# An audio tower on one core: stores and pads moved ahead at the changes of input set, and another work order with three output banks in the last three convolution rounds

## The chip, the cores and the metric

The kernel runs on one core of a Trainium2 chip (trn2). The metric is the device time of one execution in microseconds (us); the time of a version is the median of its runs.

## The reference

64 clips of 10240 samples go through four strided convolutions, each followed by a normalisation over the 128 channels and a ReLU; then a small MLP gives each time step an importance, and the importances pool 128 steps to 64. Attention and routed experts follow.

```python
h = relu(_cnorm(_conv(x, conv0_w, conv0_b, 5, 3), n0_w, n0_b))
h = relu(_cnorm(_conv(h, conv1_w, conv1_b, 4, 2), n1_w, n1_b))
h = relu(_cnorm(_conv(h, conv2_w, conv2_b, 2, 1), n2_w, n2_b))
h = relu(_cnorm(_conv(h, conv3_w, conv3_b, 2, 1), n3_w, n3_b))
f = jnp.transpose(h, (0, 2, 1))
z = gelu(f @ mlp_w1 + mlp_b1)
z = gelu(z @ mlp_w2 + mlp_b2)
imp = sigmoid((z @ mlp_w3 + mlp_b3)[..., 0]) + TEMP
```

Every product of fp32 numbers is done as three matmuls over rounded parts (high by high, high by low, low by high), so each operand has a high part and a low part.

## The kernel before, in words

**Engines and order.** Each engine has its own program, written out in rounds `g` = 0 to 18. Nothing but semaphores ties them together, and each engine works strictly in its written order. Round `g` runs conv1 of the four clips 4g to 4g+3 (rounds 0 to 15), conv3 of group g-2 and conv2 of group g-1. Work of the MLP is a chain of small steps ("pieces", generators called `ahead_steps`); `pull(ahead_steps, n)` puts the next n of them into an engine's program. On TensorE a step is three matmuls. Rounds 15, 16 and 17 are the last three with convolutions: few are left, and MLP pieces fill the rest.

**A round.** TensorE (PE): the four conv1 of 24 matmuls each with the single matmuls of conv0 for the next clip between them, then conv3 (12) and two conv2 (12 each). ScalarE (ACT) takes each sum out of PSUM (`centre`: a copy to `Y` and a square to `sq`, counted by `y_done`), VectorE (DVE) normalises (`normalise`, into `N`), ACT applies ReLU (`relu`, into `AF`), and DVE splits into high and low parts (`split`), which the next level's convolution waits for (`al_done`). The variances of a round are summed by PE (`variances`), inverted by DVE, rooted on ACT (`batch_roots`, which needs a function table other than Gelu's), stored to DRAM and read back spread over the partitions (`wide`, into `RB`). GpSimd (POOL) fills the border columns (`borders0` for conv1, `borders` for the others) and issues the loads of the conv0 rows (`load`).

**Input sets.** conv0's rows are made for 16 clips at a time, 11 rows of 256 KB per set, on DVE, ACT and POOL (`scale`, `high`, `low`) in rounds 2, 3, 6, 7, 10, 11. SP stores them to DRAM (`store`), and `load` of clip 16, 32 or 48 waits until all 11 have landed (`rows_stored`). That load stands at the head of `borders0` of clip 14, 30 or 46, in rounds 3, 7 and 11: the changes of set. A small transposition on PE (`turn`) for the next set's variances stands inside conv1.

**Banks.** The sums of conv1, conv2 and conv3 alternate between PSUM banks 2 and 3 (`conv_bank_of`, `left_before`); conv0 has banks 0, 1, 5 and 6, the MLP sums banks 0, 1 and 7, the logits bank 2.

## Time and profile before

| | |
|---|---|
| median of 3 runs | 1132.22 us (1130.19 to 1132.94) |
| the profiled execution | 1133.09 us; span of its instructions 1131.3 us |
| PE busy | 1025.9 us, 91% of the span |
| DVE, ACT, POOL busy | 65%, 55%, 30% |
| granted TensorE clock, mean | 0.969 of full |

The span is cut into rounds of about 37 to 47 us up to 703 us, the three last convolution rounds up to about 774 us, the MLP to about 960 us and the attention and experts to the end.

### The profile page before, as it was taken

What the parts mean: (1) busy time and instruction counts of PE and PEld (TensorE: products, weight loads), DVE (VectorE), ACT (ScalarE), POOL (GpSimd) and SP (SyncE); (2) the same over time, 40 slices, a digit from 0 to 9 for tenths busy, and PEclk for the clock granted to TensorE, in tenths of its full rate; (3) what the DMA queues carried; (4) which work ended last, traced back from release to release, by engine and by line L of the source; (5) the groups of instructions that cost most, each with busy time, mean ns of one, the idle gap of its engine ahead of it and who ended that gap; (6) DMA issues with size and microseconds to landing.
All of it is one profiled execution on the core that took longest, in us unless ns stands there. A gap on an engine that the chain in (4) does not pass through costs nothing.

```text
span 1131.3 us, 16086 instructions
## 1 busy us (share of the span) xinstructions
PE 1025.9 (91%) x5066; PEld 792.8 (70%) x5066; DVE 733.7 (65%) x1637; ACT 616.8 (55%) x1163; POOL 343.9 (30%) x764
## 2 busy tenths in 40 slices
PE   4299997999997999997999998899999999899998
PEld 3177765777765777765777776657777777678886
DVE  5657674677774677774677577663533646499983
ACT  2254564665664665663666566654434434467665
POOL 1522152222252222252233222100300503187841
PEclk9599998999998999998999999999999999999998
DMA  2512244223244133243323321203000000123222
GB/s 65 154 34 73 54 130 123 59 75 95 57 136 124 52 82 92 52 135 109 102 78 96 85 67 38 66 29 108 1 1 1 1 1 1 30 62 81 77 75 59
DMA packets 63203, 78.09 MB, mean 69 GB/s; under 512 B 16795, under 2 KB 45502, under 8 KB 60622
## 3 DMA queue, kind: packets, MB, share of 16 engines
q1 hardware_dynamic: 57474, 59.63, 17.9%
q0 software_dynamic: 5120, 17.31, 6.2%
q8 instruction: 41, 0.67, 0.3%
q14 instruction: 44, 0.36, 0.1%
q10 hardware_dynamic: 524, 0.12, 0.1%
HBM read 54.51 MB, written 13.93 MB: 60 GB/s over the span
## 4 chain that ended last, share of the span: by engine, by line
PE 61%; DVE 16%; issue 7%; ACT 6%; DMA 4%; POOL 3%; SPq 1%; ACTq 0%; DVEq 0%; POOLq 0%
PE bank L1026 21%; PE bank L1432 17%; PE bank L1051 7%; PE bank L1008 4%; DVE A L867 3%; DVE N L848 3%; PE bank L1076 2%; ACT AF L669 2%; PE bank L1884 2%; DMA scratch<-S 2%; PE bank L993 1%; PE bank L1445 1%; DVE ps L795 1%; DVE A L838 1%; DVE A L869 1%
## 5 line engine op out<-in xcount | busy, mean ns | idle before, releaser
L1026 PE MATMUL bank<-A,wc 128*128 128x512 f32 x1536 | 414.5, 405 | 23.9 <-POOL A L563 22.0
L1026 PEld LDWEIGHTS bank<-A,wc 128*128 128x128 f32 x1536 | 290.8, 192 | 103.6 <-POOL A L563 24.2
L838 DVE SCALAR_TENSOR_TENSOR A<-bank,A 128x512 fp32r<-128x512 f32 x256 | 171.3, 684 | 148.6 <-ACT A L637 146.9
L637 ACT ACTIVATE A<-bank 128x512 fp32r<-128x512 f32 x256 | 149.6, 597 | 128.1 <-PE bank L1008 124.9
L1432 PE MATMUL bank<-A,R 128*128 128x512 f32 x768 | 183.3, 392 | 3.8 <-ACT Y L1346 2.6
L1432 PEld LDWEIGHTS bank<-A,R 128*128 128x128 f32 x768 | 143.4, 188 | 40.0 <-ACT Y L1346 4.7
L1051 PE MATMUL bank<-A,wc 128*128 128x512 f32 x576 | 153.7, 402 | 16.1 <-DVE A L869 12.0
L1051 PEld LDWEIGHTS bank<-A,wc 128*128 128x128 f32 x576 | 105.9, 188 | 51.0 <-DVE A L869 23.1
L1008 PE MATMUL bank<-R,W 128*128 128x512 f32 x256 | 101.7, 402 | 24.2 <-DMA R<-scratch 24.2
L648 ACT ACTIVATE Y<-bank,bc 128x512 f32<-128x512 f32 x112 | 76.8, 686 | 81.1 <-PE bank L1026 58.0
L550 POOL DMA_DIRECT2D R<-scratch x64 | 34.2, 535 | 259.8 <-PE bank L1008 226.0
L1346 ACT ACTIVATE Y<-bank,cols 128x512 f32<-128x512 f32 x64 | 44.0, 688 | 110.2 <-PE bank L1432 110.1
L669 ACT ACTIVATE AF<-N,cols 128x512 f32<-128x512 f32 x96 | 78.4, 851 | 32.3 <-DVE N L848 32.3
L1390 DVE CAST A<-sq 128x512 fp32r<-128x512 f32 x64 | 32.9, 515 | 95.1 <-ACT sq L1346 94.9
L572 POOL CAST A<-A 128x2 fp32r<-128x2 f32 (+1 forms) x96 | 34.8, 362 | 188.2 <-DVE A L869 188.2
L848 DVE TENSOR_TENSOR N<-RB,Y 128x512 f32<-128x512 f32 x112 | 74.1, 685 | 19.6 <-DMA RB<-roots 19.6
L650 ACT ACTIVATE sq<-bank,bc 128x512 f32<-128x512 f32 x112 | 76.4, 683 | 0.0
L1008 PEld LDWEIGHTS bank<-R,W 128*128 128x128 f32 x256 | 49.3, 193 | 35.9 <-issue 24.5
L1561 POOL TENSOR_TENSOR sd<-sd,power 128x4 f32<-128x4 f32 (+1 forms) x48 | 45.9, 956 | 87.7 <-DVE sd L1675 87.7
L869 DVE TENSOR_TENSOR A<-AF,A 128x512 fp32r<-128x512 f32 x96 | 66.6, 693 | 3.3
L945 DVE RECIPROCAL iv<-vs 128x128 f32<-128x128 f32 x72 | 64.9, 929 | 0.6
L563 POOL CAST A<-A 128x2 fp32r<-128x2 f32 x256 | 52.8, 254 | 33.4 <-issue 25.4
(150 smaller groups left out, 1298.4 us busy)
## 6 DMA issues: line engine op xcount, KB each, us to landing
RB<-roots SPq DMA_DIRECT2D x112, 256.0 KB, 3.8
scratch<-S SPq DMA_DIRECT2D x44, 256.0 KB, 2.9
R<-scratch POOLq DMA_DIRECT2D x64, 176.0 KB, 3.3
GW<-wx SPq DMA_DIRECT2D x64, 129.0 KB, 2.2
R<-scratch POOLq DMA_DIRECT2D x64, 88.0 KB, 3.7
xs<-in_xpad SPq DMA_DIRECT2D x4, 642.5 KB, 6.5
wx<-in_wr SPq DMA_DIRECT2D x1, 2064.0 KB
out<-O SPq DMA_DIRECT2D x16, 128.0 KB, 2.2
```

The lines of the kernel that those rows point to most:

```text
L637: nc.scalar.activation(A0[:, slot, 0, r, 1:T1 + 1], P0[r][:, :], ACT.Relu).then_inc(h0_high, 1)
L648: nc.scalar.activation(sums_of(par, tile), src[:, :], ACT.Identity, bias=bias)
L650: nc.scalar.activation(squares_of(par, tile), src[:, :], ACT.Square, bias=bias).then_inc(y_done, 1)
L669: nc.scalar.activation(dst, src, ACT.Relu, scale=cols[:, CG + level - 1:CG + level], bias=cols[:, CN + level - 1:CN + level]).then_inc(rel ...
L838: nc.vector.scalar_tensor_tensor(A0[:, slot, 1, r, 1:T1 + 1], P0[r][:, :], 0.0, A0[:, slot, 0, r, 1:T1 + 1].bitcast(F32), ALU.max, ALU.sub ...
L848: nc.vector.tensor_tensor(N[:, slot, :], RB[:, at % NWIDE, :], sums_of(1 - par, tile), ALU.mult)\
L869: nc.vector.tensor_tensor(lo, src, hi.bitcast(F32), ALU.subtract).then_inc(al_done, 1)
L945: nc.vector.reciprocal(iv[:, c], vs[:, c]).then_inc(iv_done, 1)
L1008: nc.tensor.matmul(P0[r][:, :], W0[:, :], R[:, slot, :].rearrange("p (e r q) -> p r e q", e=CHUNKS, r=4)[:, r], start=True, stop=True)\
L1026: mm = nc.tensor.matmul(conv_bank(g, s)[:, :], wc1[:, w, tap, :], A0[:, s % 2, x, r, o:o + T1], start=(n == 0), stop=(n == 23))
L1051: mm = nc.tensor.matmul(dst[:, :], wc23[:, wp, first + tap, :], buf[:, x, psi, cl, o:o + w], start=(n == 0), stop=(n == 11))
L1432: mm = nc.tensor.matmul(bank[z_bank(n)][:, :], lhs, rhs, start=(kc == 0 and at == 0), stop=(kc == depth - 1 and at == 2))
```

## The change

Five edits. (1) In the rounds that end a set SP issues the last three row stores ahead of the first three wide reads. (2) `borders0` of clips 14, 30 and 46 fills its pads ahead of the load of the next set's first clip. (3) `turn` in the fourth conv1 stands after matmul 22 instead of 14. (4) In the last three convolution rounds conv2 and conv3 use banks 5, 6 and 3 in turn. (5) In those rounds the high parts of the second MLP layer's weights are made by POOL instead of ACT, PE, DVE and ACT pull other numbers of MLP pieces, and ACT works in another order.

```diff
             rows(0)
             if has(g, "batch"):
                 roots_stored(g)
+            rows(1)
             wides(0, 3)
-            rows(1)
...
-            if clip + RSLOTS < B:
+            first = (clip + RSLOTS) % SET == 0
+            if clip + RSLOTS < B and not first:
                 load(clip + RSLOTS)
...  the four pad copies
+            if clip + RSLOTS < B and first:
+                load(clip + RSLOTS)
...  gpsimd, step(): after the last borders0 of round 15
+            if has(g, "conv1") and not has(g, "next"):
+                pool.wait_ge(mlp_in, 32)
+                pool.wait_ge(conv0_done, B * 4)
+                for k in range(KC):
+                    nc.gpsimd.tensor_copy(W2[:, 0, k, :], raw2[:, k, :]).then_inc(s.w2_high, 1)
...  scalar, step(): round 15, then 16, then 17
-                    order = relus[:4] + centres[:1] + ahead[:2] + relus[4:5] + ahead[2:3] + relus[5:6] + ahead[3:] + relus[6:] \
-                        + [gelu_ahead] + centres[1:2] + [gelu_ahead] + centres[2:3] + [gelu_ahead] + centres[3:] + [gelu_ahead]
+                    order = relus[:4] + centres[:1] + relus[4:6] + [gelu_ahead] * 2 + centres[1:2] + relus[6:] + [gelu_ahead] \
+                        + centres[2:3] + [gelu_ahead] + centres[3:]
-                order = [gelu_ahead] * 3 + relus[:5] + [gelu_ahead] + relus[5:] + centres + [gelu_ahead]
+                order = [gelu_ahead] * 4 + relus[:2] + [gelu_ahead] + relus[2:] + [gelu_ahead] + centres
-                order = [gelu_ahead] * 3 + relus[:2] + [gelu_ahead] + relus[2:] + centres + [gelu_ahead]
+                order = [gelu_ahead] * 4 + relus[:2] + [gelu_ahead] + relus[2:] + centres
...  vector, step(): ahead of the norms, and at the round's end
-                pull(ahead_steps, 3)
+                pull(ahead_steps, 6 if g < LAST else 3)
-                pull(ahead_steps, 5)
+                pull(ahead_steps, 5 if conv1 else 2)
...  tensor
-                    f[14] = lambda: turn(step_at(g, s))
+                    f[14 if s < 3 else 22] = lambda: turn(step_at(g, s))
-                pull(ahead_steps, 15 if g == NG else 14)
+                pull(ahead_steps, 20 if g == NG else 18)
...
+FIRST_WIDE = convs_before(NG - 1) + GS
 def conv_bank_of(g, n):
-    return 2 + (convs_before(g) + n) % 2
+    at = convs_before(g) + n
+    return 2 + at % 2 if at < FIRST_WIDE else (5, 6, 3)[(at - FIRST_WIDE) % 3]
```

GpSimd in round 3, the first change of set, before: row parts (`S`), the load of clip 16 (22 rows, then 11), the pads of clip 14 (`CAST A<-A`), the load of clip 17, the pads of clip 15.

```order
L538 TENSOR_TENSOR S<-ps,S 128x256 x3
L550 DMA R<-scratch 22x2048
L551 DMA R<-scratch 11x2048
L563 CAST A<-A 128x2 x4
L550 DMA R<-scratch 22x2048
L551 DMA R<-scratch 11x2048
L563 CAST A<-A 128x2 x4
```

The same place of the changed kernel:

```order
L538 TENSOR_TENSOR S<-ps,S 128x256 x3
L564 CAST A<-A 128x2 x4
L550 DMA R<-scratch 22x2048
L551 DMA R<-scratch 11x2048
L550 DMA R<-scratch 22x2048
L551 DMA R<-scratch 11x2048
L564 CAST A<-A 128x2 x4
```

The pads of clip 14 went ahead of the load that waits for the rows; the pads of clip 15 still stand behind it.

ScalarE at the end of round 15, before: the centre of the last conv1 (`Y`, `sq` from `bank,bc`), weight parts (`R<-raw`), ReLUs (`AF`, `F`), and the four first Gelus (`sq<-bank,cols`) with the centres of conv3 and the two conv2 between them.

```order
L648 ACTIVATE Y<-bank,bc 128x512
L650 ACTIVATE sq<-bank,bc 128x512
L676 ACTIVATE R<-raw 128x512 x2
L669 ACTIVATE AF<-N,cols 128x512
L676 ACTIVATE R<-raw 128x512
L669 ACTIVATE AF<-N,cols 128x512
L676 ACTIVATE R<-raw 128x512
L669 ACTIVATE F<-N,cols 128x512
L1346 ACT_TABLE_LOAD
L1346 ACTIVATE sq<-bank,cols 128x512
L648 ACTIVATE Y<-bank,bc 128x512
L650 ACTIVATE sq<-bank,bc 128x512
```

The same place of the changed kernel:

```order
L656 ACTIVATE Y<-bank,bc 128x512
L658 ACTIVATE sq<-bank,bc 128x512
L677 ACTIVATE AF<-N,cols 128x512 x2
L1345 ACT_TABLE_LOAD
L1345 ACTIVATE sq<-bank,cols 128x512 x2
L656 ACTIVATE Y<-bank,bc 128x512
L658 ACTIVATE sq<-bank,bc 128x512
L677 ACTIVATE F<-N,cols 128x512
L1345 ACTIVATE sq<-bank,cols 128x512
L656 ACTIVATE Y<-bank,bc 128x512
L658 ACTIVATE sq<-bank,bc 128x512
```

The weight parts are gone, and two Gelus now stand ahead of the centre of conv3 where one stood.

TensorE from the end of round 15's conv1 to round 16's convolutions, before: MLP pieces read `Fp`, `wc,W` or `A,R`; convolutions are `A,wc`; `sq,selV` is the sum of variances.

```order
L1432 MATMUL bank<-Fp,W 128x512 x6
L1051 MATMUL bank<-A,wc 128x512 x24
L1432 MATMUL bank<-Fp,W 128x512 x3
L1051 MATMUL bank<-A,wc 128x512 x12
L1432 MATMUL bank<-Fp,W 128x512 x3
L1076 MATMUL bank<-sq,selV 32x512 x7
L1432 MATMUL bank<-A,R 128x512 x12
L1432 MATMUL bank<-wc,W 128x512 x6
L1432 MATMUL bank<-A,R 128x512 x12
L1432 MATMUL bank<-wc,W 128x512 x6
L1432 MATMUL bank<-A,R 128x512 x21
L1051 MATMUL bank<-A,wc 128x512 x12
```

The same place of the changed kernel:

```order
L1431 MATMUL bank<-Fp,W 128x512 x9
L1052 MATMUL bank<-A,wc 128x512 x24
L1431 MATMUL bank<-Fp,W 128x512 x3
L1052 MATMUL bank<-A,wc 128x512 x12
L1077 MATMUL bank<-sq,selV 32x512 x7
L1431 MATMUL bank<-A,R 128x512 x12
L1431 MATMUL bank<-wc,W 128x512 x6
L1431 MATMUL bank<-A,R 128x512 x12
L1431 MATMUL bank<-wc,W 128x512 x6
L1431 MATMUL bank<-A,R 128x512 x36
L1444 MATMUL bank<-Y,cols 1x512 x4
L1052 MATMUL bank<-A,wc 128x512 x36
```

No piece stands between the last conv2 and the variances any more, and 15 more matmuls and the first logits stand ahead of round 16's conv3.

## Rows read from the trace of the kernel before

**Rows 1.** PE's waits over the whole span: total, times, longest (us)

```profile
PE bank L1026 <- POOL A L563: 22.0, 3, 7.4
PE bank L983 <- DVE var L783: 8.7, 5, 1.7
```

**Rows 2.** Timeline of round 3: start, length, operation [idle before, releaser]

```profile
172.91 2.37 POOL L538 TENSOR_TENSOR S<-ps,S 128x256 fp32r<-128x256 f32 x3 [2.02 <-ACT S L621]
174.76 1.04 SPq L483 DMA_DIRECT2D roots<-rs  x2
...
176.98 1.28 SPq L492 DMA_DIRECT2D RB<-roots  x3
...
178.31 1.56 SPq L478 DMA_DIRECT2D scratch<-S  x3
...
185.12 0.55 POOL L550 DMA_DIRECT2D R<-scratch  x1 [9.84 <-DMA scratch<-S]
...
186.16 0.56 POOL L563 CAST A<-A 128x2 fp32r<-128x2 f32 x4
...
186.76 2.07 PE L1026 MATMUL bank<-A,wc 128*128 128x512 f32 x4 [7.40 <-POOL A L563]
...
189.06 8.66 PE L1026 MATMUL bank<-A,wc 128*128 128x512 f32 x32
...
190.54 1.28 DVE L848 TENSOR_TENSOR N<-RB,Y 128x512 f32<-128x512 f32 x2
```

**Rows 3.** Timeline of round 3: its second conv2 begins

```profile
204.77 1.44 PE L1051 MATMUL bank<-A,wc 128*128 128x512 f32 x5 [0.41 <-DVE A L869]
```

**Rows 4.** Busy by stretch; the column before the last two is the clock

```profile
186.00:188.00 2.00, 1.24 (x3) 1.05 (x4) 0.00 (x0) 0.00 (x0) 0.71 (x5) 0.50 0.58 146
```

**Rows 5.** Timeline of round 15: the same 32 matmuls at full clock

```profile
680.10 7.59 PE L1026 MATMUL bank<-A,wc 128*128 128x512 f32 x32
```

**Rows 6.** Timeline of round 6 (no change of set), DVE

```profile
314.64 1.28 DVE L848 TENSOR_TENSOR N<-RB,Y 128x512 f32<-128x512 f32 x2
```

**Rows 7.** Timeline of round 6: its second conv2 begins

```profile
327.78 3.07 PE L1051 MATMUL bank<-A,wc 128*128 128x512 f32 x12 [0.39 <-DVE A L869]
```

**Rows 8.** Timeline of round 4: the turn, and the second conv2

```profile
236.82 0.42 PE L983 MATMUL bank<-ident,xs 128*85 128x128 f32 x2 [1.75 <-DVE var L783]
...
246.74 2.64 PEld L1051 LDWEIGHTS bank<-A,wc 128*128 128x128 f32 x12 [0.47 <-DVE A L869]
```

**Rows 9.** Costliest groups: line, operation, count, busy, mean ns

```profile
L648 ACT ACTIVATE Y<-bank,bc 128x512 f32<-128x512 f32 x112 | 76.8, 686 | 81.1 <-PE bank L1026 58.0
L1346 ACT ACTIVATE Y<-bank,cols 128x512 f32<-128x512 f32 x64 | 44.0, 688 | 110.2 <-PE bank L1432 110.1
L669 ACT ACTIVATE AF<-N,cols 128x512 f32<-128x512 f32 x96 | 78.4, 851 | 32.3 <-DVE N L848 32.3
```

**Rows 10.** Timeline of round 15's end and of round 16

```profile
699.06 0.69 ACT L1346 ACTIVATE sq<-bank,cols 128x512 f32<-128x512 f32 x1 [1.10 <-DVE A L1392]
...
702.95 1.92 PE L1076 MATMUL bank<-sq,selV 128*32 128x512 f32 x14 [1.10 <-ACT sq L650]
...
721.99 3.08 PE L1051 MATMUL bank<-A,wc 128*128 128x512 f32 x12 [2.84 <-DVE A L869]
...
735.11 1.06 PE L1076 MATMUL bank<-sq,selV 128*32 128x512 f32 x6
```

**Rows 11.** Timeline of rounds 17 and 18

```profile
752.96 3.08 PE L1051 MATMUL bank<-A,wc 128*128 128x512 f32 x12 [1.79 <-DVE A L869]
...
757.39 1.04 PE L1076 MATMUL bank<-sq,selV 128*32 128x512 f32 x2
...
774.12 3.03 PE L1432 MATMUL bank<-A,R 128*128 128x512 f32 x12 [0.69 <-DVE A L1392]
```

**Rows 12.** GpSimd by form: count, busy, mean ns, idle before

```profile
L1247 POOL TENSOR_SCALAR cs_less_n<-cs_less_n 128x520 f32<-128x520 f32 x16 | 12.4, 778 | 1.4
```

**Rows 13.** The line that makes rows on DVE: ns min/median/max

```profile
L795 DVE TENSOR_TENSOR ps<-xs,rstd x40: 587/677/1168, 29.0 to 512.7; 128x256 f32<-128x256 f32 x40
```

More of the change, by code:

```diff
@@ L670, in relu @@
                                  bias=cols[:, CN + level - 1:CN + level]).then_inc(relu_done, 1)
-        def w2_high_part(k):
-            if k == 0:
-                act.wait_ge(mlp_in, 32)
-                act.wait_ge(conv0_done, (B - 1) * 4)
-            nc.scalar.activation(W2[:, 0, k, :], raw2[:, k, :], ACT.Copy).then_inc(s.w2_high, 1)
         def gelu_ahead():
@@ L719, in step @@
             if conv1:
-                ahead = [lambda r=r: relu0(g * 4 + 4, 0, r) for r in range(4)] if has(g, "next") else \
-                    [lambda k=k: w2_high_part(k) for k in range(KC)]
+                ahead = [lambda r=r: relu0(g * 4 + 4, 0, r) for r in range(4)] if has(g, "next") else []
             if conv1:
@@ L1130, in step @@
             elif conv1_on:
-                pull(ahead_steps, 2)
+                pull(ahead_steps, 3)
                 conv3(g, {})
@@ L1135, in step @@
                 conv2(g, 1, {})
-                pull(ahead_steps, 1)
             elif g == NG:
@@ L1139, in step @@
                 conv3(g, {})
-                pull(ahead_steps, 1)
                 conv2(g, 0, {})
@@ L1440, in logits @@
             if i == 0:
-                pe.wait_ge(y_done, convs_before(NG + 1))
+                pe.wait_ge(y_done, FIRST_WIDE)
             until(pe, logit_rows, i)
@@ L1966 @@
 BORDER_TAPS = ((1, 0), (1, 1), (0, 2), (0, 3))
+FIRST_WIDE = convs_before(NG - 1) + GS
 def conv_bank_of(g, n):
-    return 2 + (convs_before(g) + n) % 2
+    at = convs_before(g) + n
+    return 2 + at % 2 if at < FIRST_WIDE else (5, 6, 3)[(at - FIRST_WIDE) % 3]
 def left_before(g, n):
-    return max(convs_before(g) + n - 1, 0)
+    at = convs_before(g) + n
+    if at < FIRST_WIDE:
+        return max(at - 1, 0)
+    return (0, 0, at - 3)[at - FIRST_WIDE] if at < FIRST_WIDE + 3 else at - 2
 SET_GROUPS = SET // GS
```

## The prediction

> **What bounds the kernel now.** I read the page first, then PE's waits, then the timelines of the places they point to. PE is busy 91% of the span, so the other engines matter only where PE stands still. Its waits show two causes that the change addresses. Three times, at the changes of set, it waited for pads of `borders0`, 22.0 us in all, and five times for the variance before a `turn`, 8.7 us [rows 1]. The third place is the last three convolution rounds, where the waits have many causes.
>
> At a change of set the timeline names the whole chain [rows 2]. PE stopped 7.40 us before 186.76, at 179.36, at the middle of clip 14's conv1. The pads it needed stood on GpSimd behind the load of clip 16, and that load waited 9.84 us for the last three row stores, which SP had issued from 178.31 on, behind the roots and three wide reads. So a pad that needed nothing from the next set waited for it. The stall costs more than its length: the granted clock was 0.50 of full, which is 1.2 GHz, when PE resumed [rows 4], and four matmuls took 2.07 us, where full clock gives 0.95 (32 in 7.59 us, 0.237 each [rows 5]); the next 32 took 8.66 instead of 7.59. That is 2.2 us more, so 9.6 us a change of set and 29 us for the three.
>
> **Edits 1 and 2, changes of set.** GpSimd ends its row parts at 172.91 + 2.37 = 175.3 and four pads take 0.56 [rows 2]. Their data are ready: the first 12 matmuls of this conv1 need all four low parts of clip 14, and PE had run them by 179.36. The stall is gone. What is late next? DVE's normalisation comes behind the low part of clip 15's last conv0 row. Before, this conv0 followed four matmuls behind the stall, at 188.8, and the normalisation began at 190.54, 1.7 later [rows 2]. Now the four matmuls end at 180.3 and it begins at 182.0. From there to the second conv2 the kernel before took 204.77 - 190.54 = 14.2 us [rows 2, 3], with the slow clock holding back ScalarE's centre; in round 6 it took 327.78 - 314.64 = 13.1 [rows 6, 7]. So this conv2 begins at 195.1 instead of 204.77, 9.7 sooner. PE by itself would be there after 65 matmuls, 179.4 + 15.4 = 194.8, so this chain of DVE sets the end by a little.
>
> Two things could take some of it back. Clip 15's pads still stand behind the waiting load. SP is done with the roots at 175.8; three row issues of 0.52 each end by 177.4 [rows 2]. Before, GpSimd began its load 5.3 us after the last of the three was issued (179.87 to 185.12), with 768 KB of wide reads ahead of the rows in the queue. Even at 5.3 us the load begins at 182.7. Two loads of 1.05 us each and the pads of 0.56 end at 185.4, and PE wants them at 182.5 + 12 x 0.237 = 185.3. Without the reads ahead I expect the rows 2 us sooner. And the wide reads themselves are issued 0.4 later and lie behind the 768 KB of rows, while the normalisation wants the first of them at 182.0. I take off 0.3 a time for that: 9.4 x 3 = **28.2 us**. Bounds: 29 from above, and 5 a time (15) from below if the rows still land late and pads or reads hold PE back.
>
> **Edit 3, turn.** It stands 8 matmuls later, 1.9 us, and the wait was 1.75 [rows 8], so the wait itself goes, and the transposition comes at the same moment as before. But the second conv2 of that round already waited for DVE's split (0.47 on the weight load [rows 8]), and DVE's chain hardly starts sooner: only the centre of the last conv1 is earlier, which frees about 0.3 us on ScalarE. I count 0.3 x 5 = **1.4 us**; bounds 0 and 8.7.
>
> **Edits 4 and 5, last rounds.** Round 15 first. Three banks remove the wait of the second conv2 for ScalarE, and ScalarE loses four weight parts. But the two first Gelus now stand ahead of the centre of conv3, and the second one writes the same buffer as the first: it has to wait until DVE has split it. That is why it waited 1.10 us for DVE, until 699.06, in the kernel before, too [rows 10], and DVE was working without a pause towards it, so it comes at about 698.8 at best. Before, the centre of conv3 was done by then; now it, a ReLU, a Gelu, a centre, a Gelu and a centre are all behind it. In busy times that is three Gelus of 0.69, three centres of 1.37 (copy and square) and one ReLU of 0.85 [rows 9], 7.0, less about 0.1 for each of seven overlaps: 6.3 us. The variances come at 705.1 instead of 702.95 [rows 10].
>
> The weight parts are now on GpSimd, right behind clip 63's pads (about 683.1), while DVE does the first splits. No row shows a 128x512 copy there; the nearest is a one-input operation of 128x520, 0.78 us [rows 12], so I take 0.8 each, 3.2 in all (from below 0.3, from above 1.4 each). The price is on DVE: its row operation takes 0.59 us alone and up to 1.17 beside GpSimd's [rows 13], half speed. About 1.3 us of DVE's splits fall there, and everything up to the second Gelu shifts: variances at 706.4, 3.4 late. The Trainium skill, SBUF — State Buffer, Who interferes with whom, says that a DVE instruction with two SBUF inputs and a GpSimd instruction that reads SBUF block each other fully for the whole instruction. By that rule DVE could lose the entire 3.2 us and the variances come at 708.3; the row shows a slowdown of two, which blocking in turns would also give, and I stay with the row.
>
> PE meanwhile ends its last conv2 at about 699.1 and has nothing before the variances, since the piece between them was moved ahead. It waits about 7 us where it waited 1.10 [rows 10]. After the 7.40 us stall the clock was at half [rows 4]; I expect the same here, 2.2 us more. Together round 15 costs 3.4 + 2.2 = 5.6.
>
> Round 16: before, variances to variances was 735.11 - 702.95 = 32.2 us, with a wait of 2.84 before conv3 [rows 10]. Four more steps and the logits now fill it: 12 matmuls and about 1.0. PE arrives at conv3 20.7 us after the variances, the splits after 19.0 (721.99 - 702.95). It loses 1.7 there, gains the waits behind, and the length is 31.1: 1.1 less. Round 17 was 757.39 - 735.11 = 22.3 [rows 10, 11]. Here PE has 22 steps ahead of conv3, and one of them, the first-layer piece for the fourth group, needs a split of features that DVE does only after the round's norms. I place that split at 17.8 us after the variances, when PE has stood before it since 15.1 (1.1 of variances, 54 matmuls, the logits and one wait of 0.5 for a Gelu, by my count), then 2.8 of pieces, conv3 (3.1) and 1.4: 24.9, so 2.6 more. Round 18, to the point where PE needs the next splits, was 774.12 - 757.39 = 16.7 [rows 11]; the square root comes sooner because fewer Gelus stand ahead of it: 14.4, 2.3 less. In sum rounds 16 to 18 give back 0.8. All the MLP work behind is the same, and PE is at it without a pause. Last rounds: 5.6 - 0.8 = **4.8 us longer**, of which I take 4.2, since some of DVE's lag meets ScalarE's slack.
>
> **Sum.** -28.2 - 1.4 + 4.2 = -25.4. The profiled execution was 1133.09 us at a span of 1131.3, so 1107.7 us; it lay 0.9 above the median 1132.22. Against the median: **1107 us**.
>
> **Rivals.** (a) The last rounds get shorter, as more pieces fill them: for it, PE waited 2.84, 1.10, 1.79 and 0.69 there [rows 10, 11]; against it, the chain through DVE and ScalarE is as long as before. Removing these 6.4 instead of adding 4.2 gives 1132.2 - 28.2 - 1.4 - 6.4 = 1096; half of it 1099. (b) The stall at the set only moves, to clip 15's pads or to the first wide reads, and 5 us a time remain of the gain: 1132.2 - 15 - 1.4 + 4.2 = 1120. For it, the load still precedes those pads, and 2.7 us of margin hang on the landing. (c) Slower: the clock that falls in round 15's new wait stays at half, because PE keeps meeting waits up to 774. Each us at half clock costs half a us of matmul time. The gain of 29.6 less 2.6 for the late variances is used up after 54 us at half clock; from 706 to 774 would be 68 us, 34 lost, 1139. Against it, PE works nearly without a pause from the variances on. (d) The edits do nothing, because another semaphore holds clip 14's conv1 as long: 1132. The profile names the pads as releaser three times [rows 1], which speaks against it. (e) DVE is held for the whole of each copy on GpSimd: variances at 708.3, 1.9 us more than I sum up, 1109. It lies inside the forecast's own range and has 0.15 of its chance. The rule of the Trainium skill's SBUF — State Buffer, Who interferes with whom, named above, would make it so.
>
> **How the numbers follow.** Forecast 0.57, (a) 0.21, (b) 0.16, (c) 0.03, (d) 0.03. The forecast's own range is 1103 to 1112. The range of 8 in 10 takes in the nearer half of (a) and a part of (b): 1099 to 1116. A measurement of this kernel can tell about 0.3%, 3.4 us, from no change. Faster 0.95 (forecast, a, b), same 0.02, slower 0.03.
>
> **What would show it.** At the changes of set no wait for pads above 1 us, clock 1.00, the second conv2 near 195, and the row stores landing before 183. The turn without a wait, but 1 to 1.7 us more before the second conv2. In round 15 the second Gelu waiting for DVE ahead of conv3's centre, PE waiting 5 to 8 us for the variances, the clock at half after it. Wrong would be: rounds 15 to 18 shorter than before, waits on DMA or pads in rounds 3, 7 and 11, or a change of more than 2 us in the MLP and the attention.

## The result and the profile after

The changed kernel took 1115.35 us (median of 4 runs, 1113.35 to 1117.57) against 1132.58 us for the kernel before in the same session. The ratio is 0.9857 (95% interval 0.984 to 0.9875): 1.4% faster, by 16 us where 25 had been forecast. The time forecast was 1107 us, with 8 times in 10 between 1099 and 1116; the median lies at its upper end, and 1132.22 times the measured ratio is 1116.03, just outside.

The profiled execution took 1117.57 us at a span of 1115.8; before it was a span of 1131.3. The 15.5 us between the spans can be laid out by stretch, since the variances of each round are a mark that both traces have. From the last of the marks, the PE piece at 774.12 before [rows 11] and at 758.58 after, both have 357.2 us to go. That these two are equal is partly luck. The first 12 matmuls of that piece took 5.49 us after and 3.03 before [rows 11], because the clock had fallen, and near the end it was at half in the kernel before alone (0.50 from 1118 to 1122), which cost about as much. The rounds left out of the table last as long as before. Lines of the changed file stand one to ten higher or lower than before: conv1 is L1027, conv2 and conv3 L1052, variances L1077, the MLP pieces L1431, ReLU L677, GpSimd's pads L564.

| stretch | before, us | after, us | change | forecast |
|---|---|---|---|---|
| start to the variances of round 2 | 124.63 | 122.25 | -2.4 | turn: -1.4 in all |
| round 3, change of set | 47.07 | 42.50 | -4.6 | -9.4 |
| round 7, change of set | 47.35 | 42.96 | -4.4 | -9.4 |
| round 11, change of set | 47.40 | 37.75 | -9.65 | -9.4 |
| the four rounds 4, 5, 8, 9, each | 41.97 | 41.60 | -0.37 | see above |
| round 15 | 40.17 | 42.99 | +2.8 | +3.4 |
| round 16 | 32.16 | 33.48 | +1.3 | -1.1 +2.2 (clock) |
| round 17 | 22.28 | 27.50 | +5.2 | +2.6 |
| round 18, to the piece | 16.73 | 14.31 | -2.4 | -2.3 |

PE's waits over the whole span after the change: who waited, for whom, us in total, times, longest. They answer to [rows 1].

```profile
PE bank L1009 <- DMA R<-scratch: 27.2, 3, 24.0
PE bank L1052 <- DVE A L870: 17.7, 20, 2.8
PE bank L1077 <- ACT sq L658: 6.8, 1, 6.8
...
PE bank L1431 <- ACT sq L1345: 3.5, 3, 2.6
PE bank L1431 <- DVE A L1391: 3.4, 1, 3.4
PE bank L1431 <- DVE wc L1381: 3.2, 1, 3.2
```

Both waits of [rows 1], 22.0 us for pads and 8.7 for the turn, are gone from the list. New are one of 6.8 us for ScalarE before the variances of round 15, 3.4 and 3.2 for splits, and two short ones for conv0 rows (27.2 less the 24.0 at the start); one of them, 1.09 us, stands in the timeline of round 3 below.

Timeline of round 3 after the change, the columns as in [rows 2]: start, length, engine, operation, idle time before and its releaser.

```profile
173.49 1.50 SPq L478 DMA_DIRECT2D scratch<-S  x3
...
174.31 0.56 POOL L564 CAST A<-A 128x2 fp32r<-128x2 f32 x4 [1.39 <-issue]
...
175.09 1.63 SPq L492 DMA_DIRECT2D RB<-roots  x3
...
176.76 0.62 SPq L461 DMA_DIRECT2D xs<-in_xpad  x1
...
178.02 7.59 PE L1027 MATMUL bank<-A,wc 128*128 128x512 f32 x32
178.08 0.55 POOL L550 DMA_DIRECT2D R<-scratch  x1 [3.22 <-DMA scratch<-S]
...
179.79 1.35 DVE L849 TENSOR_TENSOR N<-RB,Y 128x512 f32<-128x512 f32 x2 [0.25 <-DMA RB<-roots]
...
180.12 1.31 POOL L564 CAST A<-A 128x2 fp32r<-128x2 f32 x4
180.54 10.05 SPq L492 DMA_DIRECT2D RB<-roots  x4
...
187.63 0.50 PE L1009 MATMUL bank<-R,W 128*128 128x512 f32 x1 [1.09 <-DMA R<-scratch]
...
189.56 0.69 DVE L849 TENSOR_TENSOR N<-RB,Y 128x512 f32<-128x512 f32 x1 [4.64 <-DMA RB<-roots]
...
193.04 0.98 PE L1052 MATMUL bank<-A,wc 128*128 128x512 f32 x3 [2.81 <-DVE A L870]
...
196.64 4.29 PE L1052 MATMUL bank<-A,wc 128*128 128x512 f32 x16
```

What the prediction said of the pads is there: clip 14's are filled at 174.31, the rows land by 178.08 (before 185.12), clip 15's pads start at 180.12, and the 32 matmuls that had taken 8.66 us [rows 2] take 7.59 at 178.02. But DVE's fourth normalisation stands 4.64 us, until 189.56, for a wide read. This read is the first of the four that SP issued from 180.54 on, when DVE's first normalisation had freed a slot of `RB`. The chain of work that ended last, in this stretch (start, length, what), gives its time in flight:

```profile
175.09 4.68 DMA RB<-roots
...
180.54 8.99 DMA RB<-roots
```

Nine microseconds for 256 KB, where the first took 4.68. PE then waits 2.81 us for the split, and its clock falls again. Busy time by stretch, with the clock before the last two columns:

```profile
192.00:194.00 2.00, 0.96 (x4) 0.82 (x5) 1.94 (x4) 2.00 (x5) 1.19 (x3) 1.00 0.18 62
194.00:196.00 2.00, 2.00 (x7) 1.58 (x6) 1.99 (x4) 1.98 (x5) 0.33 (x3) 0.52 0.02 4
196.00:198.00 2.00, 2.00 (x7) 1.53 (x7) 1.97 (x4) 1.73 (x3) 0.75 (x3) 0.63 0.00 0
```

The second conv2 is the last 12 of the 16 matmuls in the row at 196.64, which ends at 200.93; at 3.07 us for 12 it begins at 197.9, where it was 204.77 before [rows 3]. Of these 6.9 us the changed kernel had 2.3 before the round began, so 4.6 are the round's own, of 9.4 forecast. In round 7 DVE's wait is 5.87 us. In round 11, in which SP loads no next input set, the same normalisation waits only this long:

```profile
515.62 0.69 DVE L849 TENSOR_TENSOR N<-RB,Y 128x512 f32<-128x512 f32 x1 [0.75 <-DMA RB<-roots]
```

and that round gained 9.65. The last rounds of the changed kernel, on PE, and ScalarE's wait ahead of the second Gelu, to be read against [rows 10, 11]:

```profile
676.98 0.69 ACT L1345 ACTIVATE sq<-bank,cols 128x512 f32<-128x512 f32 x1 [4.49 <-DVE A L1391]
...
683.29 3.64 PE L1077 MATMUL bank<-sq,selV 128*32 128x512 f32 x14 [6.82 <-ACT sq L658]
686.86 4.03 PE L1431 MATMUL bank<-A,R 128*128 128x512 f32 x12
...
706.38 9.03 PE L1052 MATMUL bank<-A,wc 128*128 128x512 f32 x36
...
716.77 1.06 PE L1077 MATMUL bank<-sq,selV 128*32 128x512 f32 x6
...
735.49 1.84 PE L1431 MATMUL bank<-wc,W 128*128 128x512 f32 x6 [3.21 <-DVE wc L1381]
737.13 2.76 PE L1431 MATMUL bank<-A,R 128*128 128x512 f32 x6
739.69 3.22 PE L1052 MATMUL bank<-A,wc 128*128 128x512 f32 x12
...
744.27 1.05 PE L1077 MATMUL bank<-sq,selV 128*32 128x512 f32 x2
...
758.58 3.78 PE L1431 MATMUL bank<-A,R 128*128 128x512 f32 x8 [3.38 <-DVE A L1391]
```

Conv3 and both conv2 of round 16 run as 36 matmuls without a pause, where 2.84, 0.57 and 1.28 us of waits stood before. The price stands at both sides: 6.82 ahead of the variances at 683.29, behind which 14 sums take 3.64 us where they took 1.92 [rows 10], and 3.21 and 3.38 in rounds 17 and 18.

### The profile page after: what moved, and what is told of

The parts are those of the page before. It is cut to its first block, busy times and chain, and to the rows that moved or that the text cites. A ratio compares the mean times of both kernels' runs of the same rounds, so it can differ in the third digit from the quotient of the medians.

```text
span 1115.8 us, 16084 instructions
## 1 busy us (share of the span) xinstructions
PE 1023.8 (92%) x5066; PEld 790.7 (71%) x5066; DVE 732.6 (66%) x1637; ACT 612.9 (55%) x1159; POOL 343.5 (31%) x768
## 4 chain that ended last, share of the span: by engine, by line
PE 61%; DVE 17%; issue 6%; DMA 6%; ACT 5%; POOL 3%; SPq 1%; ACTq 0%; DVEq 0%; POOLq 0%
PE bank L1027 22%; PE bank L1431 18%; PE bank L1052 6%; DMA RB<-roots 4%; PE bank L1009 3%; DVE N L849 3%; PE bank L1077 2%; DVE A L868 2%; PE bank L1883 2%; PE bank L994 2%; DVE A L839 1%; DVE ps L796 1%; PE bank L1444 1%; ACT AF L677 1%; DVE A L870 1%
## 5 line engine op out<-in xcount | busy, mean ns | idle before, releaser
L1027 PE MATMUL bank<-A,wc 128*128 128x512 f32 x1536 | 407.0, 399 | 1.8 <-DVE A L839 1.8
L1027 PEld LDWEIGHTS bank<-A,wc 128*128 128x128 f32 x1536 | 286.2, 189 | 78.8 <-issue 15.5
L1431 PE MATMUL bank<-A,R 128*128 128x512 f32 x768 | 187.7, 400 | 7.5 <-ACT sq L1345 3.5
L1431 PEld LDWEIGHTS bank<-A,R 128*128 128x128 f32 x768 | 146.7, 192 | 44.9 <-ACT sq L1345 5.6
L1052 PE MATMUL bank<-A,wc 128*128 128x512 f32 x576 | 156.0, 407 | 17.7 <-DVE A L870 17.7
L1052 PEld LDWEIGHTS bank<-A,wc 128*128 128x128 f32 x576 | 107.8, 191 | 53.4 <-DVE A L870 28.6
L1009 PE MATMUL bank<-R,W 128*128 128x512 f32 x256 | 101.7, 402 | 27.2 <-DMA R<-scratch 27.2
L677 ACT ACTIVATE AF<-N,cols 128x512 f32<-128x512 f32 x96 | 78.8, 852 | 39.9 <-DVE N L849 39.9
L564 POOL CAST A<-A 128x2 fp32r<-128x2 f32 x256 | 51.9, 249 | 37.2 <-issue 29.2
```

Of the source, the lines that this page charges most:

```text
L677: nc.scalar.activation(dst, src, ACT.Relu, scale=cols[:, CG + level - 1:CG + level], bias=cols[:, CN + level - 1:CN + level]).then_inc(rel ...
L1009: nc.tensor.matmul(P0[r][:, :], W0[:, :], R[:, slot, :].rearrange("p (e r q) -> p r e q", e=CHUNKS, r=4)[:, r], start=True, stop=True)\
L1027: mm = nc.tensor.matmul(conv_bank(g, s)[:, :], wc1[:, w, tap, :], A0[:, s % 2, x, r, o:o + T1], start=(n == 0), stop=(n == 23))
L1052: mm = nc.tensor.matmul(dst[:, :], wc23[:, wp, first + tap, :], buf[:, x, psi, cl, o:o + w], start=(n == 0), stop=(n == 11))
L1431: mm = nc.tensor.matmul(bank[z_bank(n)][:, :], lhs, rhs, start=(kc == 0 and at == 0), stop=(kc == depth - 1 and at == 2))
```

## The experiments

Twelve kernels, in four sessions; each session has its own runs of the kernel before, so the ratios compare across sessions better than the times. For the last rounds the traces have a sharper mark than the whole time: the piece of round 18 in the last line above, which waits for a split and behind which all kernels do the same work. It is called the last mark here.

| run | built on | median us (range) | ratio to before (95%) |
|---|---|---|---|
| changed kernel | | 1115.35 (1113.35 to 1117.57) | 0.9857 (0.984 to 0.9875) |
| e1_x_last | changed | 1104.92 (1104.22 to 1106.64) | 0.9773 (0.9757 to 0.979) |
| e2_sets_turn | before | 1107.59 (1106.62 to 1109.43) | 0.9795 (0.9778 to 0.9811) |
| e3_pads_only | before | 1114.33 (1112.15 to 1115.71) | 0.9846 (0.9829 to 0.9862) |
| e4_rows_only | before | 1116.73 (1113.65 to 1118.32) | 0.9878 (0.9862 to 0.9895) |
| e5_old_end | before | 1099.84 (1099.34 to 1101.29) | 0.9726 (0.9709 to 0.9742) |
| e6_banks_only | e5 | 1101.10 (1100.40 to 1103.56) | 0.9740 (0.9721 to 0.9759) |
| e7_centre_first | e1 | 1103.00 (1101.54 to 1105.34) | 0.9752 (0.9731 to 0.9773) |
| e8_conv3_first | e1 | 1104.29 (1103.07 to 1106.01) | 0.9763 (0.9744 to 0.9781) |
| e9_round17 | e1 | 1104.40 (1102.08 to 1105.60) | 0.9751 (0.9737 to 0.9764) |
| e10_round17_centre | e7, e9 | 1098.85 (1096.49 to 1103.21) | 0.9693 (0.968 to 0.9706) |
| e11_more16 | e5 | 1115.06 (1113.77 to 1115.77) | 0.9842 (0.9829 to 0.9855) |
| e12_less16 | e10 | 1104.15 (1102.65 to 1106.65) | 0.9764 (0.9749 to 0.9779) |

### e1: is it the input load in SP's queue?

```diff
             wides(0, 3)
-            if g % SET_GROUPS == SET_GROUPS - 1 and set_at(g) + 1 < NSETS:
-                load_x(set_at(g) + 1)
             rows(2)
             wides(3, 5)
             rows(3)
             wides(5, 7)
             rows(4)
+            if g % SET_GROUPS == SET_GROUPS - 1 and set_at(g) + 1 < NSETS:
+                load_x(set_at(g) + 1)
```

> The changed kernel with one move: in rounds 3 and 7 SP issues the load of the next input set (642 KB, L461) behind all wide reads of the round, not between the third and the fourth. My theory: the fourth wide read, issued at 180.54 and landed 9.0 us later, stands behind this load in SP's queue; in round 11, which has no such load, it took 5.1 us. Then DVE's waits for the fourth wide read in rounds 3 and 7 (4.64 and 5.87 us) fall below 1.5 us, as the 0.75 of round 11, the rounds 3 and 7 last 37.4 to 37.8 us from variances to variances instead of 42.5 and 43.0, and the time falls by 10 us, from 1115.4 to 1105. Rival: what delays the fourth wide read is the sum of transfers (row stores and the reads of conv0 rows that GpSimd issues 7 us sooner than before). Then it keeps at least 3 of its 4 to 6 us of wait and the time stays within 1112 to 1116. Second rival: the input set lands too late for the turns of rounds 4 and 8 and PE waits there; 1108 to 1112.

Measured: 1104.92 us, rounds 3 and 7 last 37.31 and 37.28 us. SP's issues and DVE's fourth normalisation in round 3 of this kernel:

```profile
174.89 11.13 SPq L492 DMA_DIRECT2D RB<-roots  x7
...
184.98 0.69 DVE L849 TENSOR_TENSOR N<-RB,Y 128x512 f32<-128x512 f32 x1 [0.26 <-DMA RB<-roots]
...
186.06 0.62 SPq L461 DMA_DIRECT2D xs<-in_xpad  x1
...
192.47 3.08 PE L1052 MATMUL bank<-A,wc 128*128 128x512 f32 x12 [0.40 <-DVE A L870]
```

The wide reads of this round took 3.2 to 5.0 us from issue to landing where they took 3.0 to 9.0. The row stores and GpSimd's reads of rows are issued where they were, and the wait is gone: the input load was the cause and the sum of the other transfers was not. The second conv2 begins at 192.47. The prediction had 195.1, from a round that began as in the kernel before, and this one began 2.5 us sooner: 192.6. So DVE's chain had been worked out rightly, for a kernel without this load. The Trainium skill, DMA: Bandwidth & Descriptors, Queues, rings and completion order, says that all copies of SP share one row of rings and that on each DMA engine descriptors are taken in ring order. The 8.99 us behind the load and the 5.0 without it agree. But order in SP's queue is not all of it. GpSimd's reads of rows, in another queue, took 7.1 to 9.7 us to land in round 3 of the changed kernel and 3.5 to 5.1 here, so the load also held up transfers that did not stand behind it, and PE's 1.09 us of wait for rows went with it. Which share of the 4.64 us is order and which is the sharing of the DMA engines no run here separates: e1 took the load out of both at once.

### e2, e3, e4: the edits of the change of set apart

e2 is the kernel before with edits 1 to 3, e3 has edit 2 alone, e4 edit 1 alone; their diffs are the corresponding hunks of the change.

> The kernel before with edits 1, 2 and 3 (stores, pads, turn), and its last three convolution rounds as they were. My theory: the traces give 22.5 us gained up to the variances of round 14 and 6.9 us lost behind them, and the parts do not touch each other: 1132.6 - 22.5 = 1110 in the profiled span's terms less 0.5 of scatter at the start, so about 1109 to 1110. Rival: the last rounds cost only what I had forecast, 4.2, and the rest is scatter between profiled executions: 1111 to 1112. Second rival: the new last rounds cost nothing, since their waits come back elsewhere: 1115.

Measured: 1107.59, 7.8 us less than the changed kernel and 1.5 to 2.5 less than I had written, of which 1.5 come from the kernel before, which took 1131.12 beside these runs where I had started from 1132.6. From the variances of round 14 to the end e2 takes 469.1 us (636.83 to 1105.9) and the changed kernel 475.5 (640.30 to 1115.8): 6.4 us for the last rounds, close to my 6.9. The two profiled executions lie 9.9 us apart, more than the medians, and nearly all the rest of that, 3.4 us, is in rounds 3, 7 and 11, which in this execution last 40.74, 41.78 and 37.29 where the same instructions took 42.50, 42.96 and 37.75: how long the read behind the load stays in flight differs from execution to execution (DVE waits 3.72 us in round 3 here, 4.64 there). Both rivals, 1111 and more, fell.

> The kernel before with edit 2 alone: the pads of clips 14, 30 and 46 ahead of the load that waits for the row stores; the stores stay behind three wide reads. My theory: PE's wait for these pads goes, but the load begins at 184 to 185 as before, and clip 15's pads behind it come at 187, some 2 us after PE wants them; and the fourth wide read stands behind the input load, which here is issued 3 us later than in the changed kernel. The rounds 3, 7 and 11 gain 3, 3 and 7 us: 1132.6 - 13 = 1119 or 1120. Rival: the pads alone were the stall and the order of stores does nothing: 1132.6 - 18.6 = 1114, with waits for pads under 0.5 us.

Measured: 1114.33. The time is the rival's and the mechanism mine, so neither had it right. PE still waits 10.2 us for pads in three places. Round 3 of this kernel:

```profile
184.70 0.55 POOL L550 DMA_DIRECT2D R<-scratch  x1 [7.83 <-DMA scratch<-S]
...
187.38 4.58 PE L1029 MATMUL bank<-A,wc 128*128 128x512 f32 x12 [2.56 <-POOL A L564]
188.68 0.69 DVE L851 TENSOR_TENSOR N<-RB,Y 128x512 f32<-128x512 f32 x1 [1.76 <-DMA RB<-roots]
```

The load begins at 184.7, clip 15's pads come 2.56 us late, as expected. What I had added twice is the wide read: it flies while PE stands for the pads anyway, and only 1.76 us of it show. Rounds 3, 7 and 11 gained 6.2, 3.9 and 5.9 (47.07 to 40.90 and so on) instead of 3, 3 and 7.

> The kernel before with edit 1 alone: the last three row stores ahead of the first three wide reads; the load still ahead of clip 14's pads. In the changed kernel the load began at 178.1, 3 us behind the last store. My theory: it does so here too, about 178 to 180, the pads come at 180 to 181.5, and of PE's 7.4 us of wait 1 to 2.2 are left; DVE waits for the fourth wide read as in the changed kernel. Gain 14 to 16 us, 1117 to 1119. Rival: the rows do not land sooner, or the load behind them is held by something else: 1130 to 1132, waits for pads of over 6 us.

Measured: 1116.73, PE's three waits for pads are 8.1 us in all. Round 3:

```profile
178.79 0.55 POOL L550 DMA_DIRECT2D R<-scratch  x1 [5.15 <-DMA scratch<-S]
...
180.43 1.19 PE L1026 MATMUL bank<-A,wc 128*128 128x512 f32 x4 [2.68 <-POOL A L563]
```

The stores alone bring the load from 185.12 to 178.79, of which 1.6 us are the earlier begin of this round. So each edit alone is worth 14 to 17 us, and the two together about 20 (e2's 23.5 less the turn's 3.3): both shorten the same wait, so most of what one gains the other would have gained too.

### e5, e6: what the new last rounds cost

e5 is e2 with the late input load of e1. e6 adds edit 4 alone, the three banks.

> The kernel with edits 1, 2 and 3, the input load behind the wide reads as in e1_x_last, and the last three convolution rounds of the kernel before (no edits 4 and 5). My theory: the new last rounds cost 5 to 7 us whatever happens at the changes of set, so 1104.9 - 6 = 1099 (1098 to 1100). Rival: part of the cost seen in the last rounds was scatter or is given back behind them: 1102 to 1105.

> As e5_old_end, with edit 4 alone added: banks 5, 6 and 3 for the conv2 and conv3 sums from the last conv2 and conv3 of round 15 on. In the kernel before the second conv2 of round 15 waited 2.67 us for ScalarE to free a bank. My theory: that wait goes, but the variances behind it wait for ScalarE's centres, which come as before, so the gain is 0 to 1 us: 1098 to 1100 as e5_old_end. Rival: the bank wait was on the path, 2 to 3 us come off. Second rival: without the new work order it makes another wait, for the logits' bank 2, and is slower by 1 to 2.

Measured: e5 1099.84, that is 5.1 less than e1, which differs by edits 4 and 5 alone; by the traces it is 5.2 (468.4 against 473.6 us from the variances of round 14 to the end). Edits 4 and 5 cost 5 to 7 us, shown twice (e1 against e5, the changed kernel against e2). e6 took 1101.10, 1.1 above what I had written and 1.3 more than e5 with intervals that overlap: nothing gained. Its variances of round 15:

```profile
670.44 2.61 PE L1079 MATMUL bank<-sq,selV 128*32 128x512 f32 x14 [3.99 <-ACT sq L653]
```

In e5 the second conv2 waited 2.68 us for a bank and the variances 0.66 for ScalarE; here the conv2 does not wait, and the variances wait 3.99 and begin 40.17 us behind the last ones, 0.9 sooner than in e5 (41.10) and as in the kernel before. Round 16 gives 0.6 of it back (32.55 for 31.94): conv3 stands behind a wait of 2.62 us there as in e5 (2.83), but then runs its 12 matmuls at half clock (4.43 us, in e5 3.08). From the variances of round 14 to the end the two take 468.3 and 468.4 us. Removing this wait for a bank, which a wait for the same engine follows, brought nothing.

### e7 to e10: which part of edit 5 costs it

```diff
e7, ScalarE in round 15
-  relus[:4] + centres[:1] + relus[4:6] + [gelu_ahead] * 2 + centres[1:2] + relus[6:] + [gelu_ahead]
-      + centres[2:3] + [gelu_ahead] + centres[3:]
+  relus[:4] + centres[:1] + relus[4:6] + [gelu_ahead] + centres[1:2] + relus[6:] + centres[2:3]
+      + [gelu_ahead] + centres[3:] + [gelu_ahead] * 2
e8 and e9, TensorE behind the variances
-  pull(ahead_steps, 20 if g == NG else 18)
+  pull(ahead_steps, 20 if g == NG else 14)
e8 alone, behind conv3 in round 17
+  pull(ahead_steps, 4)
```

> e1_x_last (all edits, late input load) with another order on ScalarE in round 15: behind the first Gelu stand the centre of conv3, the ReLU and the centre of the first conv2, then the second Gelu and the last centre, then two Gelus. My theory: in the changed kernel the second Gelu waited 4.49 us for DVE's split of the first and held back the three centres; now the variances come 3 to 4 us sooner, PE's wait of 6.8 us before them falls to 2 to 4, and the time by 3 to 5 us, to 1100 to 1102. Rival: the chain Gelu, split, Gelu of four links bounds the pieces behind the variances anyway, and what the variances gain is waited for there: 1104 to 1106, with a new wait of 3 us or more of a piece.

> e1_x_last with four steps of TensorE in round 17 put behind conv3 instead of ahead of it; the first of them reads the features of the fourth group, for whose split (DVE, L1381) PE waited 3.22 us. conv3's own input was split about 2 us sooner. My theory: that wait shrinks to under 0.5 and conv3 begins 5 us sooner, so the variances of round 17 come 4 us sooner and the time falls by 2.5 to 3.5 us, to 1101.5 to 1102.5. Rival: the time is set by the splits of the Gelus behind the variances, and PE meets them earlier: 1104 to 1106.

> e1_x_last with TensorE pulling 14 steps instead of 18 behind the variances in round 17 (20 stay in round 16), so conv3 stands right behind the logits and the four steps come behind it and behind the variances of round 17; in e8_conv3_first they stood between conv3 and the variances, which then began at 730.98 and 3 us late. My theory: PE's 3.2 us before the split of features goes, the variances of round 17 come at 726 to 728 instead of 731.4, and the waits behind them (2.53 and 1.55 us) shrink since more pieces are left: 3 to 4 us less than e1_x_last, 1101 to 1102. Rival: as in e8_conv3_first the chain variances, square root, wide read, split behind them sets the end whatever the order, and the time stays at 1104 to 1105.

> e9_round17 and e7_centre_first together: conv3 of round 17 ahead of the four steps, and in round 15 the centres ahead of the second Gelu. My theory: the two are at different places and their gains add: e9_round17 less 2 us, 1099 to 1100, level with e5_old_end (1099.8). Rival: one chain through rounds 15 to 18 bounds both, and nothing is added to e9_round17.

e7: the variances of round 15 came 4.4 us sooner (38.59 for 42.99) and PE's wait fell from 6.8 to 2.4, as expected. The time fell by 1.9, half of what I wrote. At the last mark, too, 1.9 us are left (114.5 us behind the variances of round 14, 116.4 in e1). The rest went in round 16 (33.30 for 31.89) and round 17 (28.56 for 27.48), where more of the matmuls ran at half clock. The wait at the mark is longer than in e1 (3.13 for 1.55), but e1 had lost the same just ahead of it, with 12 matmuls at half clock, so round 18 lasts 14.1 us in both:

```profile
667.84 3.43 PE L1077 MATMUL bank<-sq,selV 128*32 128x512 f32 x14 [2.42 <-ACT sq L658]
...
743.78 5.49 PE L1431 MATMUL bank<-A,R 128*128 128x512 f32 x12 [3.13 <-DVE A L1391]
```

e8: the 3.22 us for the features went, but 1.84 stand before conv3 and 3.36 at the last mark, which comes 1.2 us sooner than in e1, and the time is e1's within its scatter. e9, with the variances of round 17 5.7 us sooner in their round (21.80 for 27.48), took 0.5 us less by the medians and 2.5 by the ratios, whose intervals just overlap. Its row at the last mark:

```profile
742.50 4.62 PE L1431 MATMUL bank<-A,R 128*128 128x512 f32 x12 [3.33 <-DVE A L1391]
```

That piece began at 745.48 in e1. From the variances of round 14 it is 113.1 us here and 116.4 there, so 3.3 us are gained up to it, as much as I had written; at half clock (4.62 for 3.03) about half is lost again. My price for round 17's wait was too high in e8, and in e9 it held up to the mark only, so that the whole time lies with the rival.

e10, with e7's and e9's edits, took 1098.85, 6.1 us less than e1 by the medians (9 by the ratios), where e7 and e9 alone took 1.9 and 0.5 less (2.4 and 2.5). By the times this is more than their sum. The traces show that it is the sum up to the last mark:

| run | variances of round 14 to the last mark, us | from there to the end, us |
|---|---|---|
| kernel before | 111.3 | 357.2 |
| changed kernel | 118.3 | 357.2 |
| e1_x_last | 116.4 | 357.2 |
| e5_old_end | 111.4 | 357.0 |
| e7_centre_first | 114.5 | 357.3 |
| e9_round17 | 113.1 | 358.5 |
| e10_round17_centre | 111.5 | 360.7 |

1.9 and 3.3 us add to 5.2, and e10 has 4.95. The profiled execution of e10 was its slowest (1103.21 of a range from 1096.49), and what it lost lies behind the mark: its clock was at half from 1086 to 1094, near the end, where e7's stayed full. So e10 is level with e5 at the mark, and the two orders, Gelus ahead of centres in round 15 and the four steps ahead of conv3 in round 17, account for all that edits 4 and 5 cost in e1; what else is in the two edits adds up to nothing. By its ratio e10 is the fastest kernel of all (its interval ends at 0.9706, e5's begins at 0.9709), and by the medians it is 1 us ahead of e5; up to the mark its trace shows no such lead.

### e11, e12: pieces moved without their partners

```diff
e11, in round 16 of e5: TensorE behind the variances, and behind conv3
-  pull(ahead_steps, 15 if g == NG else 14)
+  pull(ahead_steps, 18 if g == NG else 14)
-  pull(ahead_steps, 1)
e12, in rounds 16 and 17 of e10
-  pull(ahead_steps, 20 if g == NG else 14)
+  pull(ahead_steps, 18 if g == NG else 16)
```

> e5_old_end with 18 steps instead of 15 ahead of conv3 in round 16 and none between conv3 and conv2, nothing else of edits 4 and 5. PE waited 2.83 us there for DVE's split. My theory: three steps are 2.1 us and fill that wait, but one of them only moves, and DVE's chain behind is unchanged: 1 to 1.5 us less, 1098.3 to 1098.8. Rival: the two steps are missing later, in round 17 or before the barrier, and the time stays at 1099.8.

> e10_round17_centre with two steps and the first logits behind conv3 and conv2 of round 16 instead of ahead (18 steps pulled, 16 in round 17, so what stands ahead of conv3 in round 17 stays). In e10 conv3 of round 16 began at 691.89, 1.9 us after DVE had split its input (689.96); in round 17 PE waited 1.84 for a split. My theory: conv3 of round 16 begins 1.9 sooner, the variances of round 16 about 1 us sooner, the 1.84 of round 17 is filled, and the wait of 3.47 at the end shrinks by as much: 1.5 to 2 us less than e10, 1097. Rival: the steps ahead of conv3 fill a wait that conv2 now has for its own splits, and nothing changes: 1098.9.

e11 took 1115.06, 15 us more than e5, and both of my expectations missed. PE in round 16:

```profile
699.76 2.93 PE L1434 MATMUL bank<-A,R 128*128 128x512 f32 x6 [11.95 <-DVE A L1394]
```

The last two of the steps ahead of conv3 belong to the next group and read splits that DVE makes behind all norms and splits of the round, since it pulls 3 pieces ahead of them and 5 behind. PE waited for them, and the input of the conv3 behind them had been split 9.9 us sooner (at 689.90). The change moves three of DVE's pieces ahead (6 and 2) when it moves five of PE's, and has no such wait. e12 took 1104.15, 5.3 more than e10 (8 by the ratios). Conv3 began sooner, and then, on PE and ScalarE:

```profile
689.06 3.10 PE L1052 MATMUL bank<-A,wc 128*128 128x512 f32 x12 [0.53 <-DVE A L870]
...
701.24 0.69 ACT L1345 ACTIVATE Y<-bank,cols 128x512 f32<-128x512 f32 x1 [4.77 <-PE bank L1431]
...
705.45 1.12 PE L1077 MATMUL bank<-sq,selV 128*32 128x512 f32 x6 [3.27 <-ACT sq L658]
```

The two steps moved behind conv2 finish the sum that a Gelu of ScalarE reads. It waits 4.77 us for it, and behind it stand all three centres that the variances need. I had looked at PE's and DVE's order alone.

## Why the prediction was off

**The bound and the chain at the sets: right.** Pads that needed nothing stood behind a load that waited for stores. In round 11 the whole forecast came in: 9.65 us against 9.4.

**The step that failed** is "the wide reads themselves are issued 0.4 later and lie behind the 768 KB of rows, while the normalisation wants the first of them at 182.0. I take off 0.3 a time for that". The first read did come in time (0.25 us of wait at 179.79). The fourth did not; it came 4.64 and 5.87 us late in rounds 3 and 7. It is issued when a slot comes free and lies behind the 642 KB input load, which I had not placed in the queue at all; before, this load flew while PE stood still, and at full speed nothing covers it. The term was 28.2 us and measured 18.6; the 9.6 us missing are 4.8 in round 3, 5.0 in round 7 and -0.25 in round 11, and they are more than the whole 8.4 us by which the time was off. The mechanism is near rival (b), the stall that moves "to clip 15's pads or to the first wide reads, and 5 us a time remain of the gain", in two sets of three; it had 0.16, and the range took in a part of it only.

**Edit 3:** 1.4 forecast, 3.3 measured. In rounds 4, 5, 8 and 9 the wait of 1.75 [rows 8] went and the wait before conv2, 0.47 on the weight load, became 1.98 there and the 1.55 on PE of this row; the rounds are 0.37 us shorter each, as forecast (0.3):

```profile
239.47 3.07 PE L1052 MATMUL bank<-A,wc 128*128 128x512 f32 x12 [1.55 <-DVE A L870]
```

The fifth turn stands in round 1, whose next variances came 1.8 us sooner: 36.14 us against 37.95. There the whole wait was gain.

**Edits 4 and 5:** 4.2 forecast, 6.9 in this trace and 5.1 in e1 against e5. Round 15 was read rightly: second Gelu waiting (4.49 us), centres behind it, PE waiting 6.8 (forecast about 7), clock at half behind it. Rounds 16 and 18 hit within 0.2, round 16 by luck: the same instructions took 31.89 us in e1 where they took 33.48 here and 33.3 had been forecast, since the clock came back 3 us behind PE's start there and nearly 6 here. That is also most of what separates the 6.9 from the 5.1. Round 17 was mis-sized by 2.6, of which 0.2 are a slip: the four terms 17.8, 2.8, 3.1 and 1.4 add to 25.1 and not 24.9. The split of features came 18.7 us behind the variances, not 17.8, and the twelve matmuls ahead of conv3 took 4.2 us, not 2.8, because the clock had fallen behind the 3.21 us of waiting:

```profile
738.00:740.00 2.00, 2.00 (x6) 1.62 (x5) 0.00 (x0) 0.00 (x0) 0.00 (x0) 0.50 0.00 0
```

I had counted the clock for the wait of 7 us and expected 1.7 to 2 us of standing in round 17, without a price for it. Of the reasons for the loss, the order of Gelu and centre is shown for the wait of round 15 and for 1.9 us up to the last mark (e7), the position of the four steps in round 17 for 3.3 (e9). With both turned back (e10) the mark is where it is with the old last rounds (e5), 111.5 and 111.4 us, so no net loss is left for a third reason; of the whole time they are 1.9 and 0.5 to 2.5 us.

**GpSimd's copies** took 2.46 us, 0.61 each, against 0.8 taken. Beside them DVE's two instructions on the path:

```profile
661.70 0.87 DVE L868 CAST A<-AF 128x512 fp32r<-128x512 f32 x1 [1.36 <-ACT AF L677]
662.61 0.98 DVE L870 TENSOR_TENSOR A<-AF,A 128x512 fp32r<-128x512 f32 x1
663.51 0.42 DVE L868 CAST A<-AF 128x512 fp32r<-128x512 f32 x1
```

0.87 and 0.98 where 0.42 and 0.69 are usual: 0.74 us lost in all, against my 1.3, and not the 3.2 of rival (e). Each of the two lost less than the length of one copy, 0.45 and 0.29. The rule of the Trainium skill's SBUF — State Buffer, Who interferes with whom, has whoever comes first hold the shared ports for the whole of its instruction. Taken for one instruction at a time the rows agree with it; rival (e), in which DVE is held for all four copies in a row, they exclude.

**Rivals (a), (c), (d):** the last rounds did not get shorter; the clock recovered within 6 us each time; the edits acted.

## What to carry to other kernels

When a stall goes, list what was in flight during it, in the order of each queue: a large load that cost nothing under the stall delays every small read issued behind it once the engines no longer stop, and here it took back half of the gain in two places of three. Put a load that is needed a round later behind the reads that are needed now (10 us here for one moved line). When pieces of work are moved ahead on one engine, the pieces that feed them must move on every other engine, and each engine's order must be read for what stands behind the moved piece; e11 and e12 each moved two or three pieces on one engine alone and lost 15 us, and 5 or more.

## What the runs showed of the hardware

Behind waits of PE of the same length the clock fell in some places and not in others. In e10 a wait of 1.84 us before conv3 of round 17 was followed by 12 matmuls in 4.63 us, in e9 a wait of 1.89 at the same place by 12 in 3.08; in the kernel before a wait of 2.84 was followed by full clock [rows 10], in the changed kernel one of 2.81 (before 193.04) by 0.52. Near the end of the program the same instructions met a half clock in e10 (0.50 from 1086 to 1094) and a full one in e7, and the stretch behind the last mark took 3.4 us more in e10. So the price of a wait of 2 to 3 us is the wait or the wait and about 1.5 us more, and I could not say ahead which. A 256 KB read was in flight for 3 to 5 us without the input load ahead of it in SP's queue, and for 9.0 and 10.6 behind it (7.9 and 9.4 in e2). GpSimd's reads of rows, in another queue, took 7.1 to 9.7 us with the load in flight and 3.5 to 5.1 without it (round 3 of the changed kernel and of e1). The same instructions of round 3 took 40.74 us in e2 and 42.50 in the changed kernel, so a gain that hangs on such a read is known to about 2 us.
